# Summing the residual and two expert rows in PSUM ahead of the last layer norm of a decoder layer

## The diff under test

For token groups 1 to 4 the sum z is formed by TensorE in PSUM: a product of the identity with x2 opens the group's bank, and two more products add the two expert rows once they have landed. Between the two, 60 products that nobody reads run into another bank. The statistics on VectorE and the final activation on ScalarE read these groups from PSUM. Group 0 keeps its two sums on VectorE. The sums on GpSimd are gone.

```diff
-        z = w1_raw[:, TILES * P:2 * TILES * P].rearrange("p (t d) -> p t d", d=P)
+        z0 = w1_raw[:, TILES * P:2 * TILES * P].rearrange("p (t d) -> p t d", d=P)
...
+        def z(q, t):
+
+            t0 = GROUPS[q][0]
+            return bank[q - 1][:, (t - t0) * P:(t - t0 + 1) * P] if q else z0[:, t, :]
...
-            def add_choices(q):
-                t0, t1 = GROUPS[q]
-                pool.wait_ge(ld_y[q], 16 * TOP)
-                pool.tensor_tensor(z1[:, t0:t1, :], y_in[:, 0, t0:t1, :], y_in[:, 1, t0:t1, :], ALU.add).then_inc(z1_pool, 1)
-
             for q, (t0, t1) in enumerate(GROUPS):
-                if q + 1 in POOL_GROUPS:
-                    add_choices(q + 1)
                 pool.wait_ge(mv3_ok, t1)
...
+            for p in range(2):
+                pe.wait_ge(kept[p], 16 * (PAIRS // 2 + 1))
+            for q, (t0, t1) in enumerate(GROUPS):
+                if q:
+                    pe.matmul(bank[q - 1][:, 0:(t1 - t0) * P], ident[:, :], x2_all[:, t0:t1, :], start=True, stop=False)
+            for _ in range(60):
+                pe.matmul(XB[1][:, 0:ET], w1_hi[:, 0:P], w1_hi[:, 0:ET], start=True, stop=True)
+            for q, (t0, t1) in enumerate(GROUPS):
+                if q:
+                    pe.wait_ge(ld_y[q], 16 * TOP)
+                    for k in range(TOP):
+                        last = pe.matmul(bank[q - 1][:, 0:(t1 - t0) * P], ident[:, :], y_in[:, k, t0:t1, :],
+                                         start=False, stop=(k == TOP - 1))
+                    last.then_inc(z_ps, 1)
...
-                    act.activation(o_sb[:, t, :], z[:, t, :], ACT.Identity, bias=nmr3[:, t:t + 1],
+                    act.activation(o_sb[:, t, :], z(q, t), ACT.Identity, bias=nmr3[:, t:t + 1],
...
-            added = 0
             for q, (t0, t1) in enumerate(GROUPS):
-                if q in POOL_GROUPS:
-                    dve.wait_ge(z1_pool, POOL_GROUPS.index(q) + 1)
+                if q:
+                    dve.wait_ge(z_ps, q)
                 else:
                     dve.wait_ge(ld_y[q], 16 * TOP)
                     dve.tensor_tensor(z1[:, t0:t1, :], y_in[:, 0, t0:t1, :], y_in[:, 1, t0:t1, :], ALU.add).then_inc(z1_ok, 1)
-                    added += 1
-                    dve.wait_ge(z1_ok, added)
-                dve.tensor_tensor(z[:, t0:t1, :], z1[:, t0:t1, :], x2_all[:, t0:t1, :], ALU.add).then_inc(z_ok, 1)
-                dve.wait_ge(z_ok, q + 1)
+                    dve.wait_ge(z1_ok, 1)
+                    dve.tensor_tensor(z0[:, t0:t1, :], z1[:, t0:t1, :], x2_all[:, t0:t1, :], ALU.add).then_inc(z_ok, 1)
+                    dve.wait_ge(z_ok, 1)
                 for t in range(t0, t1):
-                    dve.bn_stats(st3[:, t, :], z[:, t, :]).then_inc(zsteps, 1)
+                    dve.bn_stats(st3[:, t, :], z(q, t)).then_inc(zsteps, 1)
                 if q:
                     shift3(q - 1)
```

More of the change, by code:

```diff
@@ L262, in decoder_layer @@
         ld_y = [sem(f"ld_y{q}") for q in range(len(GROUPS))]
-        POOL_GROUPS = (2, 3)
-        z1_ok, z1_pool, z_ok = sem("z1_ok"), sem("z1_pool"), sem("z_ok")
+        z1_ok, z_ok, z_ps = sem("z1_ok"), sem("z_ok"), sem("z_ps")
         zsteps, mv3_ok, ve3_ok, rstd3_ok, nmr3_ok, o_ok, stored = (
```

## The computation

```python
def _layernorm(x, axis=-1, eps=1e-05):
    m = jnp.mean(x, axis=axis, keepdims=True)
    v = jnp.var(x, axis=axis, keepdims=True)
    return (x - m) / jnp.sqrt(v + eps)
...
    y_sel = y[topk_idx.T, tok[None, :]]
    out = jnp.einsum('kt,ktd->td', topk_scores.T, y_sel)
...
    x = _layernorm(x + _L0_ffn_ref(x, ...), axis=-1)
```

## The kernel as it stood

| what | value |
|---|---|
| time, median of 3 runs | 253.91 us (253.71 to 253.92) |
| the profiled execution's own time | 255.04 us |
| its span in the trace | 252.1 us |
| TensorE, VectorE, ScalarE, GpSimd busy | 193.6, 146.7, 116.5, 126.1 us |
| last expert product ends | 221.69 us |
| first sum of the last stage starts (line 1485) | 231.43 us |
| last activation ends | 246.38 us |

### One profiled run, no edit

How to read it: one execution, slowest core, us unless ns; L and a number is a source line. 1 busy time by engine, 2 the same in 40 slices (tenths; PEclk the granted TensorE clock), 3 DMA queues, 4 the chain that set the end, 5 groups by cost and what they waited for, 6 DMA issues and landing times.

```text
span 252.1 us, 5370 instructions
## 1 busy us (share of the span) xinstructions
PE 193.6 (77%) x1297; PEld 144.9 (57%) x1298; DVE 146.7 (58%) x567; ACT 116.5 (46%) x280; POOL 126.1 (50%) x155
## 2 busy tenths in 40 slices
PE   2599999697987979787986799699999999910000
PEld 1247675364554535455665589599999999910000
DVE  0328999787879787974676642424444433312960
ACT  2376266535445454515632365356555566400270
POOL 8004011515667584838655665355546566560860
PEclk9999999999999999999997699999999999985555
DMA  6999986070625344331014113112222222117531
GB/s 175 297 326 321 337 260 220 1 231 4 207 68 160 113 131 142 109 125 53 28 49 117 51 58 104 58 58 72 84 85 84 84 74 65 43 42 208 151 98 52
DMA packets 31539, 31.18 MB, mean 124 GB/s; under 512 B 3408, under 2 KB 27984, under 8 KB 31424
## 3 DMA queue, kind: packets, MB, share of 16 engines
q1 hardware_dynamic: 26224, 23.66, 31.2%
q0 software_dynamic: 2528, 5.22, 6.3%
q10 hardware_dynamic: 2768, 2.08, 3.2%
HBM read 13.13 MB, written 16.78 MB: 119 GB/s over the span
## 4 chain that ended last, share of the span: by engine, by line
PE 42%; DVE 12%; POOL 11%; issue 7%; ACT 5%; DMA 2%; POOLq 1%; ACTq 1%; DVEq 0%
PE ps L827 16%; PE ps L811 5%; PE ps L813 4%; PE ps L812 4%; POOL x_rows L507 4%; POOL rstd L480 2%; PE ps L627 2%; PE ps L797 2%; ACT pay L929 2%; PE ps L635 2%; PE ps L644 2%; PE ps L612 2%; DMA y_in<-y_rows 1%; POOL rstd L573 1%; ACT x L907 1%
## 5 line engine op out<-in xcount | busy, mean ns | idle before, releaser
L555 POOL DMA_INDIRECT y_rows<-prod,ridx x46 | 44.0, 957 | 34.2 <-DVE ridx L1423 25.4
L1018 ACT ACTIVATE g_sb<-ps,b_sb 128x256 f32<-128x256 f32 x92 | 36.1, 474 | 29.7 <-PE ps L813 29.7
L827 PE MATMUL ps<-w_sb,g_sb 128*128 x368 | 45.1, 276 | 0.0
L827 PEld LDWEIGHTS ps<-w_sb,g_sb 128*128 128x128 f32 x368 | 42.9, 192 | 0.7 <-issue 0.2
L507 POOL DMA_INDIRECT x_rows<-pay,rowi x32 | 34.4, 1076 | 14.8 <-issue 7.3
L1433 DVE TENSOR_TENSOR ysum<-ps,b_sb 128x256 f32<-128x256 f32 x23 | 9.8, 425 | 45.1 <-PE ps L827 45.1
L627 PE MATMUL ps<-kv,upto 128*128 128x512 f32 x64 | 32.5, 613 | 0.9 <-DVE kv L1080 0.9
L811 PE MATMUL ps<-xeT,w_hi 128*128 128x256 f16 x92 | 25.7, 280 | 3.6 <-DVE xeT L1417 1.5
L812 PE MATMUL ps<-xeT,w_hi 128*128 128x256 f16 x92 | 25.7, 279 | 0.0
L813 PE MATMUL ps<-xeT,w_lo 128*128 128x256 f16 x92 | 25.7, 279 | 0.0
L1114 DVE TENSOR_TENSOR prod<-qn,ps 128x512 f32<-128x512 f32 x32 | 21.6, 683 | 1.6 <-DVE qn L1101 0.9
(11 more groups left out here) (157 smaller groups left out, 364.7 us busy)
## 6 DMA issues: line engine op xcount, KB each, us to landing
x_rows<-padding SPq DMA_DIRECT2D x9, 1040.0 KB, 6.7
kv<-x_rows SPq DMA_DIRECT2D x23, 130.0 KB, 2.1
w_raw<-w_dram SPq DMA_DIRECT2D x1, 2048.0 KB, 10.8
xT_sb<-xT_dram SPq DMA_DIRECT2D x8, 128.0 KB, 3.5
x_sb<-x_dram SPq DMA_DIRECT2D x8, 128.0 KB, 2.9
x_all<-pay SPq DMA_DIRECT2D x8, 128.0 KB, 2.2
x_rows<-padding SPq DMA_DIRECT2D x1, 910.0 KB, 4.9
ctx_sb<-ctxT_dram ACTq DMA_DIRECT2D x1, 768.0 KB, 6.6
```

The source lines that it names most:

```text
L555: pool.indirect_dma_start(y_rows, bass.IndirectOffsetOnAxis(ap=ridx[r][:, t:t + 1], axis=0), y_sb[r][:, t, :], None).then_inc(returned[r], 16)
L827: last = pe.matmul(y_bank(j, r)[:, t * P:(t + 1) * P], g, w2_sb[:, bass.ds(e * FF + f * P, P)], start=(f == 0), stop=(f == FC - 1))
L1018: act.activation(g_sb[r % 2][:, f * ET:(f + 1) * ET], h_bank(j, r)[f], ACT.Gelu, bias=b1_sb[:, bass.ds(e * FC + f, 1)], scale=1.0 / W1_SCA ...
```

## Forecast, written ahead of the run

The prediction took the VectorE–GpSimd loop in the last layer norm to set the end. 253.91 us less 2.5 for the first two rounds, plus 0.1 for a partly visible first product, gives 251.5 us, range 250.8 to 252.7 us.

## Timing with the edit

New time over old: 0.9907, so faster.

| kernel | median | runs, lowest to highest |
|---|---|---|
| before | 253.68 us | 20, 250.52 to 255.00 |
| changed | 251.51 us | 20, 248.75 to 253.53 |

The ratio is 0.9907, 95% interval 0.9881 to 0.9932; it compares the executions within 1.5% of the fastest of their kernel, while the medians above are over all 20 and stand at 0.9914. Single executions spread over 4.5 us before and 4.8 us with the change, and the profiled one of the changed kernel (252.94 us, span 251.2 us) is among its longer ones; a second profile of the same kernel (250.48 us, span 248.7 us) is shown among the experiments, since the two differ in the very stage that was changed.

A forecast was written before the change was run, and what follows sets the result against it.

The forecast's parts named there:

- The loop sets the end: Last layer norm, five token groups: the VectorE–GpSimd loop sets the end, with rounds of 3.63, 3.08 and 2.08 us before.
- GpSimd's sums stand in the first two rounds: Last layer norm: in rounds one and two GpSimd also adds a pair of expert rows, VectorE x2; in the third neither.
- Each of the first two rounds falls to about 2.1 us: Last layer norm: with the sums of groups 1 to 4 off both engines, 1.5 + 1.0 = 2.5 us go.
- TensorE's products don't bind: Last layer norm: slowest load lands by about 237.1 us, last group wanted near 241 us; perhaps 0.3 us shows at group 1.
- The clock may fall in the pause before the rows: TensorE idles after the dummies, so products may run at the lower clock, doubling their time; hidden except perhaps 0.3 us.
- The later rounds stay: Last layer norm: rounds after the first two, the activations and the last store stay unchanged; third round 2.08 us.
- The dummies at half rate: Dummies hold group 1 past 237 us, first round over 1 us longer than second gives back: about 254.6 us; slower 0.05.

## Afterwards

### Why the prediction was right

The main cause of the faster time, 251.51 against 253.68 us, is the one forecast: the loop over VectorE and GpSimd in the last stage got shorter, because the sums left it. The stage runs from the start of the first sum on VectorE to the end of the last activation, a round of its loop from one addition of epsilon on GpSimd to the next. In a round GpSimd adds epsilon to the variances of a group and takes them to the power -0.5, and VectorE's shift of that group waits for the power. With GpSimd's two sums alone moved to VectorE, the stage took 13.77 us in place of 14.95. But with the whole change the stage gave 0.9 to 2.07 us and not 2.5, and about 0.8 us came from a place that the forecast did not know. That the sum came out at 251.5 us is partly luck: two errors cancel.

- *The loop sets the end.* Right. Its four rounds together took 10.65 us before; in the changed kernel they took 8.64 us in an execution whose TensorE clock stayed at 2.4 GHz, and 9.81 us in one where it fell to 1.2 GHz. The stage shrank by about as much: from 14.95 us to 12.88 and 14.05 us; the stores behind it did not change.
- *GpSimd's sums stand in the first two rounds.* Right, and shown alone: with GpSimd's two sums moved to VectorE and TensorE left idle, the stage took 1.18 us less, and the time was 252.75 us (ratio 0.9943, 0.9907 to 0.9979). Two rows of the kernel before show how such a sum costs time on VectorE too (start, duration, engine, line):

```profile
235.55 1.28 POOL L565 TENSOR_TENSOR w_raw<-y_in 128x512 f32<-128x512 f32 x1
235.63 1.21 DVE L1476 SCALAR_TENSOR_TENSOR nmr<-mv,rstd 128x3 f32<-128x3 f32 x1
```

  The shift takes 0.14 to 0.17 us where it does not start during such a sum; here it ended with GpSimd's sum, at 236.84 and 236.83 us. The Trainium skill, page SBUF — State Buffer, section "Who interferes with whom", says that a VectorE instruction with two inputs in SBUF contends with a GpSimd instruction that reads SBUF; the trace agrees. Where the shift came just ahead of the sum, in the kernel before with unread TensorE products added, it took 0.15 us, and GpSimd's next addition of epsilon started as the sum ended: there the sum held the round in GpSimd's own order of work.
- *Each of the first two rounds falls to about 2.1 us.* Here the prediction failed. The second did: 2.2 us. The first took 2.92 us with the clock held and 4.13 us with it fallen, where 3.63 us was the time before. The failing step is that TensorE's products don't bind and that the loop hides them but for 0.3 us at group 1, a size for which no row was given. It was worked out for the last group, which has slack, and not for group 1, which is the first that TensorE sums. The pair of float32 products of 512 columns that adds the expert rows of group 1 took 1.98 us at 2.4 GHz and 3.3 to 3.8 us with 1.2 GHz in it. With the clock held, the group landed 1.74 us after VectorE's first sum began (231.83 against 230.09 us), and its statistics started 1.68 us after VectorE was free and 0.38 us after GpSimd's power had ended; with the clock fallen VectorE waited 2.89 us. The second round waited for its pair as well, 0.97 us on VectorE with the clock held.
- *The clock may fall in the pause before the rows.* Right in kind, too small in price. With the 60 unread dummy products left out, the clock was at half from the first product on the expert rows, the pair took 3.8 us, the first round 4.69 us, and the stage 14.89 us: nothing was left of the 2.07 us that the stage gains with the clock held, and the time was 253.46 us (ratio 0.9971, 0.9937 to 1.0006). With 76 dummies the pause between the last of them and the rows was 0.55 us, the clock held, and the stage took 13.06 us; the time, 251.69 us, is not told apart from that of 60.
- *The later rounds stay.* Slightly wrong, in the kernel's favour: they went from 2.08 and 1.86 us to about 1.87 and 1.65 us. In the third, GpSimd's addition of epsilon took 0.23 us in place of 0.45; in the fourth, it took 0.24 us in place of 0.32 and the power 0.88 us in place of 1.02. VectorE's sums from SBUF, which ran beside these before, are gone; that they were the reason was not tested alone.
- *The dummies at half rate* were the strongest way to a slower end. They ran at full rate, 60 in 6.71 us. The slower end that came closest was the clock under the real products.
- *A term that was missing.* The time of an execution exceeds its span by 2.58 us on average before and by 1.78 us with the change. With the kernel before plus TensorE products that nobody reads, the stage still took 14.60 us, the mean span stayed at 251.3 us, and time minus span was 1.77 us; with 60 dummies alone it was 1.78 us. So this 0.8 us of the gain comes with the added TensorE stream, not with the sums. Why is open: a later end of TensorE's work and a longer program for it were not told apart (the pages of the profile count 9 packets on the instruction queue q8 in the kernels with the added stream and 8 in the two without, which goes with either).

The account: 0.8 us outside the span, and between 0.9 and 2.07 us in the stage by the clock, make 1.7 to 2.9 us; 2.17 us was measured between the medians. The mean spans give the same picture: 249.60 and 249.33 us in two series with the change, against 251.24 us before.

One rival is left. With all sums on VectorE and TensorE idle the mean span was 249.74 us, a difference far inside the spread of the runs, so they do not show that forming the sums on TensorE gains more within the span than taking them off GpSimd does; in single profiles the stage is 0.89 us shorter than with VectorE's sums when the clock holds, and 0.28 us longer when it falls. VectorE's sums together with a TensorE stream that nobody reads were not run; if the two gains add, this would take about 252 us (252.75 less 0.8, an estimate), against medians of 251.51 and 250.84 us with the change.

### What to carry to other kernels

Before moving work to an idle engine, price it at the first place where somebody waits for it, not at the last, with the moving operand's type and the clock that the engine will have there. In a loop over two engines, take foreign work out of the slower one's queue first: here that alone, a one-line change, gave 1.18 us of the 2.07 us that the stage gains with the clock held, and over all runs a mean span 1.5 us shorter, where the whole change gave 1.6 to 1.9 us. A stream of unread products that is to keep TensorE's clock up is worth its length only if it reaches the work that it is meant for; measure the pause between the two in more than one execution.

### What the runs showed of the hardware

The same kernel, with the same pause of 2.3 us between the last dummy product and the next product, kept 2.4 GHz in one execution and fell to 1.2 GHz in another, with 1.2 us of difference in the stage. The Trainium skill, page TensorE: Matmul & The Clock Gate, section "What's actually happening", calls the window in which activity is counted free-running, so that the point of a change varies with where the first product falls. The two profiles are in keeping with this, with the clock falling 0.6 us into the products in the one and not at all in the other; no run here shows the window itself.

Statistics cost about the same from PSUM as from SBUF, four of them 0.89 against 0.87 us; activations cost a little less, four of them 1.50 against 1.65 us.

Time minus span, 2.58 us on average with a spread of 1.1 us before, became 1.73 to 1.85 us in every run with work for TensorE behind its last expert tile. A gain of this kind stands in no row of these traces, only in the times beside the spans.
